# A hybrid attention, expert and state-space block on one core: the opening's loads by two queues, its weight pieces in another order

## The chip, the cores and the metric

The kernel runs on one core of a Trainium2 chip. A core has a matrix engine (TensorE, "PE" in the profile, its weight loads "PEld"), a vector engine (VectorE, "DVE"), an activation engine (ScalarE, "ACT"), a general engine (GpSimd, "POOL") and a queue engine (SyncE, "SP"). Each engine runs its own list of instructions in order, and they wait for one another on semaphores. TensorE writes only to PSUM, which has eight banks; VectorE and ScalarE read them. The metric is the device time of one execution in microseconds (us), taken as the median of some runs.

## The reference, cut to what matters

`x` has 8 batches of 512 tokens by 128 features. Four stages follow one another, each with a layer norm ahead of it and a residual around it:

```python
x = x + attn(_layernorm(x))      # softmax(q k^T) v, then a projection and a bias
x = x + ffn(_layernorm(x))       # 16 experts, the top 4 of each token weighted
x = x + ssm(_layernorm(x))       # Mamba2: projection, convolution, scan, gate, projection
x = x + ffn(_layernorm(x))       # the same experts again
```

Only the opening concerns us: the attention stage's first batches, and the preparation of weights that is woven into them.

## The kernel before, in words

The five engine programs are written out by hand. The attention stage is a skewed loop, `step(i, ...)` for i from -1 to 7 on every engine: step i works on the scores, softmax and values of batch i, on the layer norm and the q and v products of batch i+1, and on the output projection and the expert router of batches i-1 and i-2. The order of the calls inside `step` is the order on that engine; nothing is scheduled at run time.

The loads of the opening are issued by SyncE (lines 285 to 302): batch 0, the rows of `w_qkv`, `w_proj` and `gate_w`, batch 1, the first expert weights `w1_rows`, batches 2 to 7, the second expert weights `w2_rows`, and then smaller things. ScalarE issues six small vectors at its very start (lines 603 to 605).

TensorE first waits for the three attention weights (`w_attn`), then makes the q-k product `a_qk` (line 1522) and three transposes (1523 to 1525), spreads the small vectors over all partitions with a product with ones (line 1527, `prep_ps` 3), and waits until ScalarE has copied all of it out (`prep_sb` 3). Then comes step -1: `xn_turn(0)` transposes the normed batch 0 (line 1540), `q_proj` (1545), a weight piece, `v_proj` (1552), a weight piece.

The weights are prepared in 12 pieces, n = 0 to 11, called as `prep(b, k)` with `PREP = ((0, 2), (2, 5), (7, 5))`: n = 0 and 1 in step -1, n = 2 to 6 in step 0, n = 7 to 11 in step 1. Pieces 0 to 3 are `w1`, four experts each, 4 to 7 are `w2`, and 8 to 11 belong to the state-space stage. In each piece TensorE transposes four blocks into a PSUM bank (line 1614, or 1622 from n = 8 on), ScalarE copies the high part out (677, 680, 685), and VectorE subtracts it to get the low part (1138, 1141, 1147), which frees the bank. Piece 1 uses bank 5, all others bank 7, so TensorE waits with piece n for VectorE's low part of piece n-1 (`prep2_sb`). Bank 5 is also where `pv` puts its result.

In step 0 TensorE's order is piece 2, scores 0 to 2 (line 1533), piece 3, score 3, transposes of the first probabilities (1558), piece 4, and so on. VectorE's order is the statistics of batch 1 (1030, 1033), the maxima of scores 0 and 1 (1045), the norm of batch 1 (`xn_out`, 1039), the low parts of pieces 2 and 3, the maximum of score 2, the low part of piece 4. ScalarE's is the high part of piece 2, `exps` of rows 0 and 1 (618), the high part of piece 3, the copy `pT` of the transposed probabilities (624). Step 1 has the same order with pieces 7 to 11.

Of the kernel before, what the change touches and what calls it, by code (L numbers as in the profile page):

```python
# [10 lines left out]
ACT = mybir.ActivationFunctionType  # L11
# [7 lines left out]
NE = 16  # L19
# [20 lines left out]
def build(nc, x, w_qkv, w_proj, b_proj, W_in, conv_w, conv_b, dt_bias, A_log, Dskip, norm_w, W_out,  # L40
          ffn_scale, gate_w, gate_b, mlp1_w, mlp1_b, mlp2_w, mlp2_b, out):
    with ExitStack() as ctx:
# [17 lines left out]
        ones = sb("ones", [P, P])  # L60
# [127 lines left out]
        def bank(i):  # L188
            return ps[:, i, :]
# [94 lines left out]
        def _(eng):  # L284
            eng.dma_start(X[:, 0, :, :], x[0].rearrange("(p r) d -> p r d", r=NT)).then_inc(x_first, 16)
            eng.dma_start(qkv_rows[:, :, :], w_qkv.rearrange("(m p) d -> p m d", p=P)).then_inc(w_attn, 16)
            eng.dma_start(proj_rows[:, :], w_proj).then_inc(w_attn, 16)
            eng.dma_start(gate_rows[:, :], gate_w).then_inc(w_attn, 16)
            eng.dma_start(X[:, 1, :, :], x[1].rearrange("(p r) d -> p r d", r=NT)).then_inc(x_second, 16)
            eng.dma_start(w1_rows[:, :, :], mlp1_w.rearrange("e (i two) d -> i two e d", two=2)[:, 0]).then_inc(w_one, 16)  # L290
            eng.dma_start(X[:, 2:NB, :, :], x[2:NB].rearrange("b (p r) d -> p b r d", r=NT)).then_inc(x_rest, 16)
# [309 lines left out]
        @block.scalar  # L601
        def _(eng):
            for at, src in ((VB, b_proj), (VG, gate_b), (VDT, dt_bias), (VA, A_log), (VD, Dskip)):
                eng.dma_start(vec_row[0:1, at:at + src.shape[0]], src.rearrange("(a n) -> a n", a=1)).then_inc(w_vecs, 16)
# [5 lines left out]
            eng.activation(vpg[:, :], bank(1)[:, 0:2 * D + NE], ACT.Copy).then_inc(prep_sb, 1)  # L610
            eng.wait_ge(prep_ps, 3)
            eng.activation(vecs[:, 0:VEND], bank(2)[:, 0:VEND], ACT.Copy).then_inc(prep_sb, 1)

# [53 lines left out]
            def prep(b, k):  # L667
                if not isinstance(b, int) or b >= len(PREP) or k >= PREP[b][1]:
                    return
                n = PREP[b][0] + k  # L670
                at = bank(5 if n == 1 else 7)
                quad = n % 4
# [171 lines left out]
            def step(i, odd, first, second, third, fourth):  # L844
                if i == -1:
                    xnT_out(0, 0)
                    q_out(0, 0)
                    prep(0, 0)
                    v_out(0, 0)
                    prep(0, 1)  # L850
                    return
                if fourth:
                    router_t(R1, i - 2, 7)
                if first:
                    prep(i + 1, 0)
                if second:
                    exps(i, 0)
                    exps(i, 1)
                if first:
# [163 lines left out]
        def _(eng):  # L1023
# [104 lines left out]
            def prep(b, k):  # L1128
                if not isinstance(b, int) or b >= len(PREP) or k >= PREP[b][1]:
                    return  # L1130
                n = PREP[b][0] + k
                at = bank(5 if n == 1 else 7)
                quad = n % 4
# [208 lines left out]
            def step(i, odd, first, second, third, fourth):  # L1342
                if first:
                    ln1_stats(i + 1)
                if second:
                    maxes(i, 0)
                    maxes(i, 1)
                if first:
                    xn_out(i + 1)
                    prep(i + 1, 0)  # L1350
                    prep(i + 1, 1)
# [167 lines left out]
        def _(eng):  # L1519
# [5 lines left out]
            eng.transpose(bank(1)[:, 2 * D:2 * D + NE], gate_rows[:, :], ident[0:NE, 0:NE]).then_inc(prep_ps, 1)  # L1525
            eng.wait_ge(w_vecs, 6 * 16)
            eng.matmul(bank(2)[:, 0:VEND], ones[0:1, :], vec_row[0:1, 0:VEND], start=True, stop=True).then_inc(prep_ps, 1)
            eng.wait_ge(prep_sb, 3)

            def scores(b, par, r):  # L1530
                wait(eng, S1["q"], b + 1)
                wait(eng, S1["pT"], NT * (b - 1) + r + 1)
                eng.matmul(bank(r), qT[:, par, r * P:(r + 1) * P], xnT[:, par, :], start=True,
                           stop=True).then_inc(S1["scores"], 1)
# [26 lines left out]
            def pv(b, par, r):  # L1561
                wait(eng, S1["v"], b + 1)
                wait(eng, S1["o"], NT * b)
                wait(eng, S1["pT"], NT * b + r + 1)
                if (b, r) == (0, 0):
                    eng.wait_ge(prep2_sb, 2)
                for t in range(NT):
                    mm = eng.matmul(bank(5)[:, r * D:(r + 1) * D], probsT[:, r, t, :], v[:, par, t, :],
                                    start=(t == 0), stop=(t == NT - 1))
                mm.then_inc(S1["o_ps"], 1)  # L1570
# [29 lines left out]
            def prep(b, k):  # L1600
                if not isinstance(b, int) or b >= len(PREP) or k >= PREP[b][1]:
                    return
                n = PREP[b][0] + k
                at = bank(5 if n == 1 else 7)
                if n == 0:
                    eng.wait_ge(w_one, 16)
                if n == NE // 4:
                    eng.wait_ge(w_ffn, 32)
                if 1 < n <= NE // 2:
                    wait(eng, prep2_sb, n)  # L1610
# [179 lines left out]
            def step(i, odd, first, second, third, fourth):  # L1790
                if i == -1:
                    xn_turn(0)
                    q_proj(0, 0)
                    prep(0, 0)
                    v_proj(0, 0)
                    prep(0, 1)
                    return
                if first:
                    prep(i + 1, 0)
                if second:  # L1800
                    scores(i, odd, 0)
                    scores(i, odd, 1)
                if fourth:
                    router_turn(R1, i - 2, 7, lambda: wait(eng, R1["route"], i - 2))
# [257 lines left out]
```

## Time and profile before

| What | Before |
|---|---|
| Time, median of 3 runs (lowest to highest) | 737.75 us (736.94 to 739.01) |
| Time of the profiled execution | 737.45 us |
| Its span, first to last instruction | 735.7 us |
| TensorE busy | 708.3 us, 96% of the span |
| VectorE, ScalarE, GpSimd busy | 85%, 78%, 32% |
| TensorE's mean granted clock | 0.994 of full speed |

The profiled execution is 1.75 us longer than its span and 0.30 us below the median of the runs. Busy shares are means over the whole span; what an engine waits for in one stretch is read from the timeline, where each line has the start, the duration, the engine, the source line, what is written from what, and in brackets the idle time of the engine before it with what ended that idle time.

### The profile page before, as it was taken

Reading aid. Unit: us, or ns where it says so; the run is one execution under the profiler, and the core shown is the slowest. Engines: PE = TensorE matmul, PEld = TensorE weight load, DVE = VectorE, ACT = ScalarE, POOL = GpSimd, SP = SyncE. Lnnn points to the kernel's source line nnn. Section 1 sums busy time; section 2 is a strip of 40 time slices with the busy share of each in tenths; the row PEclk is TensorE's granted clock in tenths of the full one; section 3 lists DMA queues with packets and bytes.
Section 4 is the critical chain, followed back from the end, with each engine's and each line's share of the span. In section 5 each row is a group of like instructions: output and inputs, shape, how many; then the busy total and the mean of one; then the engine's idle time right before and its main releaser. Section 6 shows DMA issues by size and latency. Waiting matters only on the chain. (4 is left out here: it accounts for less than half of the span.)

```text
span 735.7 us, 13032 instructions
## 1 busy us (share of the span) xinstructions
PE 708.3 (96%) x3800; PEld 577.4 (78%) x3800; DVE 627.9 (85%) x1503; ACT 574.0 (78%) x1095; POOL 239.0 (32%) x389
## 2 busy tenths in 40 slices
PE   5899999999999999988999999999989999999998
PEld 3588778788788877867888888888778887887886
DVE  3568887999999899967789899899869999998996
ACT  3676677988988899765787787787678889888885
POOL 2346455000015000014667667667650000510000
PEclk9999999999999999998999999999999999999999
DMA  8000011655455555300000000000046555555751
GB/s 263 13 1 4 5 37 69 227 181 175 171 187 194 169 175 180 125 0 1 2 1 2 4 4 1 9 4 1 32 146 208 175 204 192 201 188 176 221 194 59
DMA packets 29380, 77.19 MB, mean 105 GB/s; under 512 B 4899, under 2 KB 9726, under 8 KB 29310
## 3 DMA queue, kind: packets, MB, share of 16 engines
q1 hardware_dynamic: 29156, 76.36, 31.0%
q8 instruction: 31, 0.51, 0.3%
q14 instruction: 39, 0.32, 0.1%
q10 hardware_dynamic: 154, 0.00, 0.0%
HBM read 73.73 MB, written 2.62 MB: 104 GB/s over the span
## 5 line engine op out<-in xcount | busy, mean ns | idle before, releaser
L707 ACT ACTIVATE s_ring<-ps,b1T 128x512 f32<-128x512 f32 x256 | 171.7, 689 | 35.9 <-PE ps L1680 34.6
L1163 DVE SCALAR_TENSOR_TENSOR s_ring<-s_ring,top_col,r_all 128x1024 f32<-128x1024 f32 x128 | 165.8, 1296 | 20.3 <-ACT s_ring L707 19.6
L1175 DVE TENSOR_TENSOR s_lo<-s_ring,s_hi 128x1024 fp32r<-128x1024 f32 x126 | 153.6, 1219 | 3.8 <-ACT s_hi L713 3.8
L713 ACT ACTIVATE s_hi<-s_ring 128x1024 fp32r<-128x1024 f32 x128 | 135.1, 1055 | 7.7 <-DVE s_ring L1163 7.0
L1678 PE MATMUL ps<-ffn_hi,w_hi 128*128 128x512 f32 x256 | 103.3, 403 | 0.0
L1654 PE MATMUL ps<-s_hi,w_hi 128*128 128x512 f32 x256 | 101.3, 396 | 0.8 <-DVE s_lo L1175 0.7
L1656 PE MATMUL ps<-s_hi,w_lo 128*128 128x512 f32 x256 | 101.3, 396 | 0.0
L1680 PE MATMUL ps<-ffn_hi,w_lo 128*128 128x512 f32 x256 | 101.1, 395 | 0.0
L1679 PE MATMUL ps<-ffn_lo,w_hi 128*128 128x512 f32 x256 | 101.1, 395 | 0.0
L1655 PE MATMUL ps<-s_lo,w_hi 128*128 128x512 f32 x256 | 100.8, 394 | 0.0
L523 POOL TENSOR_TENSOR ramp<-upto,dt_a 128x512 f32<-128x512 f32 x32 | 33.0, 1043 | 91.7 <-PE ps L1656 80.3
L1654 PEld LDWEIGHTS ps<-s_hi,w_hi 128*128 128x128 f32 x256 | 48.1, 188 | 14.1 <-DVE s_lo L1175 3.1
L1655 PEld LDWEIGHTS ps<-s_lo,w_hi 128*128 128x128 f32 x256 | 48.1, 188 | 11.4
L1680 PEld LDWEIGHTS ps<-ffn_hi,w_lo 128*128 128x128 f32 x256 | 48.0, 187 | 11.3
L1656 PEld LDWEIGHTS ps<-s_hi,w_lo 128*128 128x128 f32 x256 | 48.1, 188 | 11.1
L1678 PEld LDWEIGHTS ps<-ffn_hi,w_hi 128*128 128x128 f32 x256 | 48.2, 188 | 10.2
L1679 PEld LDWEIGHTS ps<-ffn_lo,w_hi 128*128 128x128 f32 x256 | 48.2, 188 | 9.9
L452 POOL TENSOR_TENSOR ffn_lo<-tT,ffn_hi 128x512 fp32r<-128x512 f32 x16 | 22.5, 1405 | 91.3 <-ACT ffn_hi L656 91.3
L432 POOL TENSOR_TENSOR rt_small<-rt_small,mhalf 128x4 f32<-128x4 f32 x32 | 37.7, 1180 | 2.5
L1240 DVE SCALAR_TENSOR_TENSOR conv_acc<-ps,conv_taps,conv_acc 128x511 f32<-128x511 f32 (+2 forms) x48 | 35.0, 742 | 1.5 <-ACT conv_acc L763 1.3
L1911 PEld LDWEIGHTS ps<-xb_tok,gram 128*128 128x128 f32 x256 | 33.8, 196 | 1.8 <-issue 0.4
L432 POOL TENSOR_TENSOR rt_small<-rt_mv,eps 128x4 f32<-128x4 f32 x16 | 7.7, 482 | 83.4 <-DVE rt_mv L1064 82.7
(263 smaller groups left out, 1549.9 us busy)
## 6 DMA issues: line engine op xcount, KB each, us to landing
r_all<-route_dram SPq DMA_DIRECT2D x128, 512.0 KB, 4.0
out_dram<-X SPq DMA_DIRECT2D x7, 256.0 KB, 4.7
X<-in_L_attn_a_x_dram SPq DMA_DIRECT2D x1, 1536.0 KB, 10.7
rows_f<-route_dram SPq DMA_DIRECT2D x48, 32.0 KB, 2.9
w_rows<-in_L_ffn_mlp_w_dram SPq DMA_DIRECT2D x1, 1024.0 KB, 7.1
route_dram<-route_cols SPq DMA_DIRECT2D x64, 8.0 KB, 1.5
X<-in_L_attn_a_x_dram SPq DMA_DIRECT2D x2, 256.0 KB, 3.4
ssm_rows<-in_L_attn_b_W_in_dram SPq DMA_DIRECT2D x1, 384.0 KB
```

What stands on the lines that cost most here:

```text
L432: eng.tensor_tensor(o, a, bb, op).then_inc(R["pool"], 1)
L707: eng.activation(s_ring[q % NR][:, e % 2, :], bank(e % 4), ACT.Silu, bias=b1T[:, e:e + 1], scale=ALPHA).then_inc(F["act"], 1)
L713: eng.activation(s_hi[q % NR][:, :, :], s_ring[q % NR][:, :, :], ACT.Copy).then_inc(F["hi"], 1)
L1163: eng.scalar_tensor_tensor(out=s_ring[q % NR][:, :, :], in0=s_ring[q % NR][:, :, :], scalar=top_col[:, 0:1], in1=r_all[q % NR][:, :, :], o ...
L1175: eng.tensor_tensor(s_lo[q % NR][:, :, :], s_ring[q % NR][:, :, :], s_hi[q % NR][:, :, :].bitcast(F32), ALU.subtract).then_inc(F["lo"], 1)
L1240: eng.scalar_tensor_tensor(out=conv_acc[:, j, s:], in0=bank(7 - k if b else 5 - k)[:, 0:SEQ - s], scalar=conv_taps[:, j, CONV_W - 1 - s:CO ...
L1654: eng.matmul(bank(6), w2_hi[:, e, :], hi, start=False, stop=False)
L1655: eng.matmul(bank(6), w2_hi[:, e, :], lo, start=False, stop=False)
L1656: mm = eng.matmul(bank(6), w2_lo[:, e, :], hi, start=False, stop=(e == NE - 1))
L1678: eng.matmul(bank(e % 4), w1_hi[:, e, :], ffn_hi[:, b, :], start=True, stop=False)
L1679: eng.matmul(bank(e % 4), w1_hi[:, e, :], ffn_lo[:, b, :], start=False, stop=False)
L1680: eng.matmul(bank(e % 4), w1_lo[:, e, :], ffn_hi[:, b, :], start=False, stop=True).then_inc(F["h"], 1)
```

## The change

Four edits, all in the opening:

- SyncE no longer issues the rows of `w_proj` and `gate_w`; ScalarE does, ahead of its six vectors. On SyncE's queue the first expert weights now go ahead of batch 1.
- The product that spreads the vectors moves on TensorE from before `xn_turn(0)` to behind it, and TensorE waits there for two copies of ScalarE instead of three. ScalarE's copy `vecs` moves behind the copy of the transposed batch. The wait for the third copy stands before the first score.
- Piece 3 uses bank 5 as piece 1 does. Pieces 2 and 3 each wait for the piece before the last, and the first `pv` waits for four low parts instead of two.
- In step 0 piece 2 comes behind the first two scores on TensorE, behind the first `exps` on ScalarE, and ahead of `xn_out` on VectorE. In step 1 VectorE does the low part of piece 7 ahead of the first two maxima.

```diff
@@ sync
             eng.dma_start(X[:, 0, :, :], x[0]...).then_inc(x_first, 16)
             eng.dma_start(qkv_rows[:, :, :], w_qkv...).then_inc(w_attn, 16)
-            eng.dma_start(proj_rows[:, :], w_proj).then_inc(w_attn, 16)
-            eng.dma_start(gate_rows[:, :], gate_w).then_inc(w_attn, 16)
+            eng.dma_start(w1_rows[:, :, :], mlp1_w...).then_inc(w_one, 16)
             eng.dma_start(X[:, 1, :, :], x[1]...).then_inc(x_second, 16)
-            eng.dma_start(w1_rows[:, :, :], mlp1_w...).then_inc(w_one, 16)
             eng.dma_start(X[:, 2:NB, :, :], x[2:NB]...).then_inc(x_rest, 16)
@@ scalar
+            eng.dma_start(proj_rows[:, :], w_proj).then_inc(w_attn, 16)
+            eng.dma_start(gate_rows[:, :], gate_w).then_inc(w_attn, 16)
             for at, src in ((VB, b_proj), (VG, gate_b), (VDT, dt_bias), (VA, A_log), (VD, Dskip)):
...
             eng.activation(vpg[:, :], bank(1)[:, 0:2 * D + NE], ACT.Copy).then_inc(prep_sb, 1)
-            eng.wait_ge(prep_ps, 3)
-            eng.activation(vecs[:, 0:VEND], bank(2)[:, 0:VEND], ACT.Copy).then_inc(prep_sb, 1)
@@ scalar, vector and tensor: prep
-                at = bank(5 if n == 1 else 7)
+                at = bank(5 if n in (1, 3) else 7)
@@ scalar: step
                     xnT_out(0, 0)
+                    eng.wait_ge(prep_ps, 3)
+                    eng.activation(vecs[:, 0:VEND], bank(2)[:, 0:VEND], ACT.Copy).then_inc(prep_sb, 1)
                     q_out(0, 0)
...
-                if first:
+                if first and i > 0:
                     prep(i + 1, 0)
                 if second:
                     exps(i, 0)
+                if i == 0:
+                    prep(1, 0)
+                if second:
                     exps(i, 1)
@@ vector: step
                 if first:
                     ln1_stats(i + 1)
+                if i == 1:
+                    prep(2, 0)
                 if second:
                     maxes(i, 0)
                     maxes(i, 1)
+                if i == 0:
+                    prep(1, 0)
                 if first:
                     xn_out(i + 1)
-                    prep(i + 1, 0)
+                    if i != 0 and i != 1:
+                        prep(i + 1, 0)
                     prep(i + 1, 1)
@@ tensor
-            eng.wait_ge(w_vecs, 6 * 16)
-            eng.matmul(bank(2)[:, 0:VEND], ones[0:1, :], vec_row[0:1, 0:VEND], ...).then_inc(prep_ps, 1)
-            eng.wait_ge(prep_sb, 3)
 
             def scores(b, par, r):
+                if (b, r) == (0, 0):
+                    eng.wait_ge(prep_sb, 3)
...
                 if (b, r) == (0, 0):
-                    eng.wait_ge(prep2_sb, 2)
+                    eng.wait_ge(prep2_sb, 4)
@@ tensor: prep
-                if 1 < n <= NE // 2:
+                if n == 2 or n == 3:
+                    wait(eng, prep2_sb, n - 1)
+                elif 1 < n <= NE // 2:
                     wait(eng, prep2_sb, n)
@@ tensor: step
                     xn_turn(0)
+                    eng.wait_ge(w_vecs, 6 * 16)
+                    eng.matmul(bank(2)[:, 0:VEND], ones[0:1, :], vec_row[0:1, 0:VEND], ...).then_inc(prep_ps, 1)
+                    eng.wait_ge(prep_sb, 2)
                     q_proj(0, 0)
...
-                if first:
+                if first and i > 0:
                     prep(i + 1, 0)
                 if second:
                     scores(i, odd, 0)
                     scores(i, odd, 1)
+                if i == 0:
+                    prep(1, 0)
```

## Rows read from the trace of the kernel before

**Rows 1.** Busy time by stretch: length, PE, PEld, DVE, ACT, POOL, clock, DMA, GB/s.

```profile
0.00:48.00 48.00, 35.87 (x219) 27.32 (x219) 23.39 (x76) 24.76 (x58) 15.72 (x35) 1.00 0.35 106
48.00:112.00 64.00, 64.00 (x434) 51.01 (x433) 54.56 (x264) 45.05 (x113) 34.84 (x62) 1.00 0.04 13
```

**Rows 2.** Timeline of PE from 0 to 48 us.

```profile
6.28 0.77 PE L1522 MATMUL ps<-qkv_rows 128*128 128x128 f32 x2 [6.28 <-DMA gate_rows<-in_L_ffn_gate_w_dram]
...
7.54 0.86 PE L1527 MATMUL ps<-vec_row,ones 1*128 1x156 f32 x2
8.79 1.11 PE L1540 MATMUL ps<-ident,xn 128*128 128x128 f32 x4 [0.39 <-ACT vecs L612]
10.59 2.07 PE L1545 MATMUL ps<-xnT,a_qk 128*128 128x512 f32 x2 [0.69 <-ACT xnT L631]
...
16.57 0.66 PE L1614 MATMUL ps<-ident,w_rows 128*128 128x128 f32 x4 [1.46 <-DVE w_lo L1138]
...
21.36 0.66 PE L1614 MATMUL ps<-ident,w_rows 128*128 128x128 f32 x4 [1.55 <-DVE w_lo L1138]
...
23.52 0.63 PE L1614 MATMUL ps<-ident,w_rows 128*128 128x128 f32 x4 [0.21 <-DVE w_lo L1138]
...
26.18 1.02 PE L1545 MATMUL ps<-xnT,a_qk 128*128 128x512 f32 x2
...
36.66 0.66 PE L1622 MATMUL ps<-ident,w_rows 128*128 128x128 f32 x4 [1.55 <-DVE w_lo L1141]
...
39.34 0.60 PE L1622 MATMUL ps<-ident,w_rows 128*128 128x128 f32 x4
...
48.00 1.88 PE L1533 MATMUL ps<-xnT,qT 128*128 128x512 f32 x4
```

**Rows 3.** Timeline of the opening: issues of two loads, VectorE's first work.

```profile
2.50 0.36 ACTq L605 DMA_DIRECT2D scale_col<-in_L_ffn_scale_dram  x1
...
3.63 0.87 DVE L1030 BATCH_NORM_STATS2 ln_st<-X 128x6 f32<-128x128 f32 x4 [1.83 <-DMA X<-in_L_attn_a_x_dram]
3.71 2.90 SPq L291 DMA_DIRECT2D X<-in_L_attn_a_x_dram  x1
```

**Rows 4.** DMA, 5.4 to 5.7 us: ScalarE's queue (packets); an issue (us to landing).

```profile
q10 hardware_dynamic: 11, 0.00, 1.8%
...
X<-in_L_attn_a_x_dram SPq DMA_DIRECT2D x1, 1536.0 KB, 10.7
```

**Rows 5.** Timeline of VectorE and ScalarE, steps -1 and 0.

```profile
6.52 1.12 DVE L1039 TENSOR_SCALAR xn<-X,ln_mv,ln_rs 128x128 f32<-128x128 f32 x4 [1.49 <-POOL ln_rs L460]
...
15.83 0.69 DVE L1138 TENSOR_TENSOR w_lo<-ps,w_hi 128x512 fp32r<-128x512 f32 x1 [0.95 <-ACT w_hi L677]
16.44 0.86 DVE L1030 BATCH_NORM_STATS2 ln_st<-X 128x6 f32<-128x128 f32 x4
17.44 0.38 DVE L1033 BATCH_NORM_AGGREGATE ln_mv<-ln_st 128x2 f32<-128x6 f32 x4
18.13 0.69 DVE L1045 TENSOR_REDUCE neg_max<-ps 128x1 f32<-128x512 f32 x1 [0.31 <-PE ps L1533]
...
18.85 0.69 ACT L618 ACTIVATE probs<-ps,neg_max 128x512 f32<-128x512 f32 x1 [0.99 <-DVE neg_max L1045]
...
19.59 1.11 DVE L1039 TENSOR_SCALAR xn<-X,ln_mv,ln_rs 128x128 f32<-128x128 f32 x4
```

**Rows 6.** Timeline of VectorE and ScalarE, step 1.

```profile
33.69 0.62 ACT L680 ACTIVATE w_hi<-ps 128x512 fp32r<-128x512 f32 x1
...
35.92 0.69 DVE L1141 SCALAR_TENSOR_TENSOR w_lo<-ps,w_hi 128x512 fp32r<-128x512 f32 x1
...
37.98 0.69 DVE L1147 TENSOR_TENSOR tapT<-ps,tapT 128x512 fp32r<-128x512 f32 x1 [1.38 <-ACT tapT L685]
```

**Rows 7.** Timeline of PE: its longest wait.

```profile
333.83 1.12 PE L1715 MATMUL ps<-ident,xn 128*128 128x128 f32 x4 [4.98 <-DVE xn L1215]
```

**Rows 8.** Busy time in a stretch behind it; columns as in rows 1.

```profile
334.00:338.00 4.00, 4.00 (x20) 4.00 (x21) 2.23 (x6) 1.70 (x6) 0.40 (x1) 0.50 0.00 0
```

More of the change, by code:

```diff
@@ L286, in _ @@
             eng.dma_start(qkv_rows[:, :, :], w_qkv.rearrange("(m p) d -> p m d", p=P)).then_inc(w_attn, 16)
-            eng.dma_start(proj_rows[:, :], w_proj).then_inc(w_attn, 16)
-            eng.dma_start(gate_rows[:, :], gate_w).then_inc(w_attn, 16)
+            eng.dma_start(w1_rows[:, :, :], mlp1_w.rearrange("e (i two) d -> i two e d", two=2)[:, 0]).then_inc(w_one, 16)
             eng.dma_start(X[:, 1, :, :], x[1].rearrange("(p r) d -> p r d", r=NT)).then_inc(x_second, 16)
-            eng.dma_start(w1_rows[:, :, :], mlp1_w.rearrange("e (i two) d -> i two e d", two=2)[:, 0]).then_inc(w_one, 16)
             eng.dma_start(X[:, 2:NB, :, :], x[2:NB].rearrange("b (p r) d -> p b r d", r=NT)).then_inc(x_rest, 16)
@@ L1131, in prep @@
                 n = PREP[b][0] + k
-                at = bank(5 if n == 1 else 7)
+                at = bank(5 if n in (1, 3) else 7)
                 quad = n % 4
@@ L1525, in _ @@
             eng.transpose(bank(1)[:, 2 * D:2 * D + NE], gate_rows[:, :], ident[0:NE, 0:NE]).then_inc(prep_ps, 1)
-            eng.wait_ge(w_vecs, 6 * 16)
-            eng.matmul(bank(2)[:, 0:VEND], ones[0:1, :], vec_row[0:1, 0:VEND], start=True, stop=True).then_inc(prep_ps, 1)
-            eng.wait_ge(prep_sb, 3)
             def scores(b, par, r):
+                if (b, r) == (0, 0):
+                    eng.wait_ge(prep_sb, 3)
                 wait(eng, S1["q"], b + 1)
@@ L1603, in prep @@
                 n = PREP[b][0] + k
-                at = bank(5 if n == 1 else 7)
+                at = bank(5 if n in (1, 3) else 7)
                 if n == 0:
@@ L1792, in step @@
                     xn_turn(0)
+                    eng.wait_ge(w_vecs, 6 * 16)
+                    eng.matmul(bank(2)[:, 0:VEND], ones[0:1, :], vec_row[0:1, 0:VEND], start=True,
+                               stop=True).then_inc(prep_ps, 1)
+                    eng.wait_ge(prep_sb, 2)
                     q_proj(0, 0)
```

## The prediction

> **What bounds the kernel now.** I read the page's busy shares first: TensorE is busy 96% of the span, far ahead of the others. Then the busy time by stretch [rows 1]: from 48 to 112 us, steps 2 to 6 of the attention stage, TensorE is busy 64.00 of 64.00 us, and in the 48 us before that only 35.87. So 12.13 us of idle TensorE lie in the stretch that the change touches, and behind it the engine has no gap at all. A microsecond by which step 2 starts earlier is a microsecond by which every engine's work behind it starts earlier, since the waits there are on other engines of the same core and not on a clock of their own. The question is only when the first score of step 2 starts, 48.00 us now [rows 2].
>
> Next the timeline of TensorE [rows 2], for who ends each gap. The 12.13 us are these: 6.28 until `gate_rows` has landed, 0.39 for ScalarE's copy `vecs`, 0.69 for the copy of the transposed batch, and 1.46, 1.55, 0.21 and 1.55 for VectorE's low parts of weight pieces 1, 2, 3 and 7. Four of the seven are the wait of a weight piece for the bank that the piece before it still holds. Last the timelines of the two engines that serve the pieces [rows 5, 6], for why they are late.
>
> **Part 1, the opening.** TensorE turns the normed batch 0 at 8.79, when `vecs` is copied. The batch itself is normed at 6.52 + 1.12 = 7.64 [rows 5]. With the vectors' product behind `xn_turn`, the turn can start some 0.05 us behind that (about the gap from one engine's end to the next one's start throughout), at 7.69: 1.10 us earlier. The matrices must be there: even if `gate_rows` landed no earlier than now, TensorE starts at 6.28 and its product and three transposes are through by 7.54, where the vectors' product now starts [rows 2]. So the move of the two loads to ScalarE is not what gives the 1.10; it makes room for it. The vectors' product moves into the wait for the copy of the turned batch, where TensorE is idle for 0.69 us anyway and the turn's own tail lies; `vecs` is copied while the q product runs, and its next user, the bias on GpSimd, has no one waiting soon. I cost these at nothing: if the cover were gone, it is the 0.86 us of the product.
>
> The loads: batch 0 is what the whole chain starts from; VectorE begins at 3.63, ended by that load [rows 3]. The 64 KB of `w_proj` are now sent at the same time. That is a quarter of the bytes of batch 0 (256 KB); beside it they can delay it by nothing, or by a fourth of the 1.83 us that VectorE waits for it: 0 to 0.46 us, and I take 0.2. The Trainium skill says (DMA: Bandwidth & Descriptors, section Issuing engines are not separate DMA queues) that transfers started by different engines run on the same 16 DMA engines and interleave, so that a second queue saves only issue time. By it the two rows come no sooner for being on another queue, and batch 0 pays; the sum would be the same 1.10 less the 0.2, and no run yet shows it. Batch 1 now lies behind the 1 MB of `w1_rows`. It is wanted at 15.3 us (below). The piece behind it on the same queue, batches 2 to 7, is issued at 3.71 and lands 10.7 us later [rows 3, 4], at 14.4, with all the same bytes ahead of it; so batch 1 is there in any case.
>
> From the turn to the low part of piece 1 every step follows the one before (copy, q product, piece 0, v product, piece 1, high part, low part), so all move by 1.10: the low part of piece 1 from 15.83 to 14.73, done at 15.42 [rows 5].
>
> **Part 2, step 0.** Now piece 2 stands first on TensorE and waits 1.46 us for that low part, until 16.57, and the scores stand behind it [rows 2]. Afterwards the scores follow piece 1 directly, at about 13.9. They are then no longer what VectorE waits for; its own order is. From the low part of piece 1: the statistics of batch 1 start at 15.34 (16.44 less 1.10) and their aggregates, now done at 17.44 + 0.38, at 16.72; the first two maxima at 16.75 and 17.4 (0.69 each, overlapping a little), done at 18.07; the first `exps` at 17.47; and behind its 0.69 on ScalarE the high part of piece 2 at about 18.2, to 18.8 (0.62 for such a copy [rows 6]). VectorE: low part of piece 2 from 18.84 to 19.53, `xn_out` (1.11) to 20.6, low part of piece 3 to 21.2. What is new is that pieces 2 and 3 lie in different banks, so TensorE doesn't wait between them; the one wait that is left is that of piece 4, which asks for the low part of piece 3. It starts at 21.25 instead of 23.52 [rows 2]: 2.27 us earlier, of which part 1 gave 1.10. Before it TensorE idles from about 18.8 on, some 2.4 us, since the scores and the first probabilities are already done. Behind piece 4 the rest of step 0 is a chain that goes through TensorE, ScalarE and VectorE in turn as before, so all of it moves by 2.27. The first `pv` waits for four low parts, which are done at 21.2, while it stands on TensorE behind two more transposes that follow piece 4: nothing.
>
> **Part 3, step 1.** The high part of piece 7 moves from 33.69 to 31.42 and ends at 32.04 [rows 6]. VectorE now does its low part at once, to 32.77, ahead of the maxima, instead of at 35.92 behind the maxima and `xn_out`. This adds a wait: VectorE stands idle from about 30 us for the high part, and behind it are queued the two maxima, for which ScalarE's `exps` wait, and `xn_out`. The maxima run from 32.8 to 34.1, `xn_out` to 35.1. TensorE has piece 8 at 32.9 instead of 36.66, and then score 3 and the first transposes; `exps` at 33.4 and 34.2; the high part of piece 8 at 35.0; its low part from 35.6 to 36.3, where it is now 37.98 to 38.67. Piece 9, which asks for it, starts at 36.3 instead of 39.34 [rows 2]: 3.0 us earlier. So this part adds 0.75, and not the 1.55 that the wait of piece 8 shows; most of that wait goes to piece 9, some 0.9 us of it.
>
> **The sum.** 1.10 + 1.17 + 0.75 = 3.0, less 0.2 for batch 0: 2.8 us at the first score of step 2, and by the rows of steps 2 to 6 at the end. The profiled execution would go from 737.45 to 734.65; it is 0.30 below the median, so that the median goes to 734.95, for which I write 735.0 us.
>
> One cost has no row. The q product takes 2.07 us the first time and 1.02 the second [rows 2], the same shape, with a granted clock of 1.00 in that stretch [rows 1]; TensorE works at about half its rate at first. If it reaches its full rate as soon after its first work as now, this moves along. If it reaches it at the same time of the clock, the v product and piece 1 each run slower for longer, up to 0.6 us lost; if earlier, the q product and piece 0 gain up to 1.5. I take nothing, and keep both ends for the range.
>
> **The rivals.**
>
> (a) The new wait lets the clock fall. Behind the idle of 4.98 us the granted clock is 0.50, which is 1.2 of the 2.4 GHz, and TensorE works at that from 333.83 to 338.00 at least, which costs half of 4.2 us, 2.1, of its work [rows 7, 8]. Behind idle times of 1.46 to 1.55 us the opening shows no such fall. The new idle time ahead of piece 4, 2.4 us, lies between the two, nearer to the short ones. If the clock falls there, at a price of 2.1, the gain is 0.7 and the time 737.0. The Trainium skill (TensorE: Matmul & The Clock Gate, section Why this matters for your kernels) warns of idle gaps between bursts of matmuls for just this reason; the trace agrees with it in the 4.98 us gap.
>
> (b) Batch 0 comes later by as much as the turn would gain, because three loads now run beside each other. Then part 1 gives nothing, parts 2 and 3 stay: 737.75 less 1.7 is 736.0. Against it, the bytes: 64 KB are too few for it.
>
> (c) Slower: the vectors come late. The q product now stands behind TensorE's wait for six vectors. The last of them is sent at 2.50, and the last packets of ScalarE's queue move before 5.7 [rows 3, 4], 3.2 us later. With two loads ahead, taken at 0.5 us of issue each (this one takes 0.36), it is sent at about 3.5, when SyncE's queue is already full of `w1_rows` and the batches. TensorE reaches the wait at 8.5. If the small packets wait behind the large loads until 14.4, the q product starts at 14.5 instead of 9.5, 5.0 later, and the kernel is 2.2 us slower: 739.9. It is slower from a landing at 11.3 on (8.5 + 2.8). Against it: they have their own queue, and at 3.71 the last large load of batches was already issued on the other one while theirs went on until 5.7.
>
> (d) The order of the pieces doesn't matter, because the attention stage behind it takes the gain back: step 2 has another chain as late as TensorE, and TensorE only looks full. Then 737.75. The 64 us without a gap speak against it [rows 1].
>
> **How the numbers follow.** Forecast, 734.2 to 735.7: 0.60. (a) 0.16. (b) 0.12. (c) 0.05. (d) 0.07. A measurement of this kernel can tell about 0.3% from no change, 2.2 us; so faster is below 735.5. Of the forecast nine tenths lie there, and a little of (b): faster 0.57. Slower is (c): 0.05. The rest is 0.38. The range goes from 733.8 (2.8 and most of the 1.5 that an earlier full rate could give) to 737.1, which takes in (a) and (b) and leaves out (c) and (d).
>
> **What would show it.** In the changed kernel: the first turn of batch 0 at about 7.7 to 7.9 us with VectorE's norm as its releaser; the first score at about 14; no idle time of TensorE before piece 2 and 3, and one of about 2.4 us before piece 4, ended by VectorE's `w_lo`, at about 21.3; VectorE idle near 30 to 32 us and piece 8 without a wait of its own; piece 9 at about 36.4 behind an idle time of 0.9; the first score of step 2 at 45.2; no idle time of TensorE from there to 109. Wrong are I and the sum if TensorE waits for the vectors ahead of the q product, if VectorE's first statistics start later than 3.9, or if the granted clock is 0.50 anywhere behind 18 us.

## The result, and the profile after

The changed kernel took 734.57 us (median of 6 runs, 733.82 to 735.45), the kernel before 737.99 beside it (6 runs): a ratio of 0.9952, interval 0.9939 to 0.9965. Run again unaltered, it took 735.94 (12 runs, 734.43 to 738.42) beside 737.59 (17 runs): 0.9974, interval 0.9962 to 0.9987. It is faster both times, by 0.5% and by 0.3%; the median of all 18 runs is 735.43. The forecast of 735.0 lies between the two medians.

Two stretches of the changed kernel's busy times, with the columns of [rows 1]; its profiled execution took 734.29 us, with a span of 732.6:

```profile
0.00:48.00 48.00, 38.83 (x228) 29.19 (x229) 25.57 (x90) 26.37 (x64) 15.72 (x35) 1.00 0.36 106
48.00:112.00 64.00, 64.00 (x448) 52.27 (x447) 53.84 (x256) 43.81 (x109) 37.23 (x67) 1.00 0.04 13
```

TensorE has 2.96 us more work in the same first 48 us, and again no gap behind them. The timeline of TensorE, to hold against [rows 2] and, in its last line, [rows 7]:

```profile
4.72 0.76 PE L1530 MATMUL ps<-qkv_rows 128*128 128x128 f32 x2 [4.72 <-DMA gate_rows<-in_L_ffn_gate_w_dram]
...
7.86 1.12 PE L1547 MATMUL ps<-ident,xn 128*128 128x128 f32 x4 [1.74 <-DVE xn L1042]
8.90 0.88 PE L1803 MATMUL ps<-vec_row,ones 1*128 1x156 f32 x2
9.75 2.05 PE L1552 MATMUL ps<-xnT,a_qk 128*128 128x512 f32 x2
...
12.44 1.73 PE L1559 MATMUL ps<-vpg,xnT 128*128 128x128 f32 x8
14.01 0.60 PE L1623 MATMUL ps<-ident,w_rows 128*128 128x128 f32 x4
...
21.70 0.63 PE L1623 MATMUL ps<-ident,w_rows 128*128 128x128 f32 x4 [2.27 <-DVE w_lo L1141]
...
33.27 0.66 PE L1631 MATMUL ps<-ident,w_rows 128*128 128x128 f32 x4
...
36.56 0.66 PE L1631 MATMUL ps<-ident,w_rows 128*128 128x128 f32 x4 [0.45 <-DVE tapT L1150]
...
331.05 1.11 PE L1724 MATMUL ps<-ident,xn 128*128 128x128 f32 x4 [4.98 <-DVE xn L1218]
```

Of the four waits for low parts in [rows 2] those of pieces 2, 3 and 8 (33.27) are gone; that of piece 4 has grown from 0.21 to 2.27, and piece 9 has a new one of 0.45. The first score of step 2 starts at 45.28, 2.72 earlier. The timeline of VectorE, against [rows 3, 5, 6]:

```profile
3.80 0.87 DVE L1033 BATCH_NORM_STATS2 ln_st<-X 128x6 f32<-128x128 f32 x4 [2.00 <-DMA X<-in_L_attn_a_x_dram]
...
15.33 0.69 DVE L1141 TENSOR_TENSOR w_lo<-ps,w_hi 128x512 fp32r<-128x512 f32 x1 [1.32 <-ACT w_hi L675]
...
32.52 0.69 DVE L1144 SCALAR_TENSOR_TENSOR w_lo<-ps,w_hi 128x512 fp32r<-128x512 f32 x1 [2.22 <-ACT w_hi L678]
33.13 1.28 DVE L1048 TENSOR_REDUCE neg_max<-ps 128x1 f32<-128x512 f32 x2
```

From such rows I cut the span at five events that every version has, and so at the places where the three parts of the prediction begin and end. The terms of a line add up to its span:

- A: VectorE's first statistics (batch 0 has landed)
- B: from there to the low part of piece 1 on VectorE (part 1)
- C: from there to piece 4 on TensorE (part 2)
- D: from there to the first score of step 2 (part 3)
- E: from there to the turn behind the long wait of [rows 7]
- F: from there to the end

| us | A | B | C | D | step 2 starts | E | F |
|---|---|---|---|---|---|---|---|
| before | 3.63 | 12.20 | 7.69 | 24.48 | 48.00 | 285.83 | 401.87 |
| after | 3.80 | 11.53 | 6.37 | 23.58 | 45.28 | 285.77 | 401.55 |
| after, run again | 4.10 | 12.11 | 6.36 | 23.58 | 46.15 | 285.76 | 403.49 |

C and D are the same to 0.01 in both profiles of the changed kernel: 1.32 and 0.90 less than before in the first. B and F are not: what differs between the two executions lies in the opening (0.30 + 0.58) and behind the long wait (1.94).

### The profile page after: what moved, and what is told of

Its sections match the earlier page's. It is cut to its first block and busy times, and to the rows that moved or that the text cites. A ratio compares the mean times of both kernels' runs of the same rounds, so it can differ in the third digit from the quotient of the medians.

```text
span 732.6 us, 13033 instructions
## 1 busy us (share of the span) xinstructions
PE 708.2 (97%) x3800; PEld 577.4 (79%) x3800; DVE 627.1 (86%) x1503; ACT 573.7 (78%) x1095; POOL 235.7 (32%) x389
## 5 line engine op out<-in xcount | busy, mean ns | idle before, releaser
L1926 PE MATMUL ps<-xb_tok,gram 128*128 128x64 f32 x256 | 32.9, 273 | 0.0
```

The costliest lines, as they stand in the source:

```text
L1926: mm = eng.matmul(bank(3)[:, h * HD:(h + 1) * HD], gram[:, c % 2, h, :], xb_tok[:, c % 2, h // 2, (h % 2) * HD:(h % 2 + 1) * HD], start=Fa ...
```

## The experiments

Each was timed in 5 rounds beside the kernel before, and its profile cut in the same way. The columns are as above; the interval is that of the ratio to the kernel before.

| run | median us (n) | interval | A | B | C | D | step 2 | E | F |
|---|---|---|---|---|---|---|---|---|---|
| e2 opening alone | 738.01 (11) | 0.9995 to 1.0013 | 3.89 | 12.65 | 7.69 | 24.47 | 48.70 | 285.76 | 402.64 |
| e3 step 0 alone | 737.22 (11) | 0.9986 to 1.0007 | 3.45 | 12.55 | 6.37 | 26.12 | 48.49 | 285.79 | 402.42 |
| e7 piece 7 alone | 737.17 (11) | 0.9981 to 0.9999 | 3.67 | 13.26 | 7.69 | 23.59 | 48.21 | 285.76 | 401.63 |
| e4 without piece 7 | 736.62 (12) | 0.9982 to 1.0001 | 3.91 | 11.71 | 6.37 | 24.48 | 46.47 | 285.77 | 402.46 |
| e1 loads back | 734.71 (12) | 0.9955 to 0.9981 | 3.40 | 12.07 | 6.36 | 25.12 | 46.95 | 285.73 | 402.82 |
| d1 gap 3.5 | 737.90 (11) | 0.9994 to 1.0012 | 4.13 | 11.28 | 7.66 | 25.23 | 48.30 | 285.82 | 401.68 |
| d2 gap 4.5 | 739.66 (8) | 1.0021 to 1.0042 | 4.25 | 12.60 | 8.67 | 25.23 | 50.75 | 285.77 | 401.38 |
| c2 piece 4 early | 734.85 (6) | 0.9945 to 0.9973 | 3.98 | 12.08 | 4.74 | 24.13 | 44.93 | 285.77 | 402.30 |
| c3 piece 8 in bank 5 | 734.40 (5) | 0.9941 to 0.9969 | 3.92 | 12.47 | 4.74 | 23.79 | 44.92 | 285.77 | 402.21 |
| c4 and loads back | 732.95 (6) | 0.9928 to 0.9957 | 3.55 | 11.33 | 4.74 | 23.79 | 43.41 | 285.74 | 402.05 |
| f1 rows behind vectors | 737.73 (11) | 0.9991 to 1.0010 | 3.54 | 15.68 | 4.74 | 23.79 | 47.75 | 285.82 | 402.13 |

### The three parts by themselves

e2 is the kernel before with the edits of part 1 (the loads, the vectors' product, its wait).

> The kernel before, with the opening's edits alone (loads, the vectors' product behind the first turn). Theory: the turn starts at 7.86 as in the changed kernel, the v product runs slower for longer as there, and the low part of piece 1 starts at 15.33 instead of 15.83; everything behind it moves by these 0.5 us, first score of step 2 at 47.5, and the time is 0.5 us below before. Rival: TensorE's full rate moves along with its first work; then 0.9 us. Rival: the attention stage takes it back; then nothing.

It gains nothing: 738.01, where the kernel before had 738.03 beside it; the 0.5 of the theory missed. C, D and E are as before (7.69, 24.47, 285.76), so it is not the attention stage behind that takes it back. The turn comes 1.11 earlier counted from the statistics, and batch 0 is 0.26 later (A), which leaves 0.85 in the timeline; two things behind the turn take more than that. TensorE in e2:

```profile
7.94 1.12 PE L1539 MATMUL ps<-ident,xn 128*128 128x128 f32 x4 [1.86 <-DVE xn L1039]
9.57 0.88 PE L1793 MATMUL ps<-vec_row,ones 1*128 1x156 f32 x2 [0.51 <-DMA scale_col<-in_L_ffn_scale_dram]
10.38 2.08 PE L1544 MATMUL ps<-xnT,a_qk 128*128 128x512 f32 x2
12.25 1.06 PE L1613 MATMUL ps<-ident,w_rows 128*128 128x128 f32 x4
13.10 1.92 PE L1551 MATMUL ps<-vpg,xnT 128*128 128x128 f32 x8
14.81 1.06 PE L1613 MATMUL ps<-ident,w_rows 128*128 128x128 f32 x4
```

TensorE waits 0.51 for the last of the vectors. And the v product takes 1.92 and piece 1 1.06, where they took 1.36 and 0.60 in the profile of before: TensorE reaches its full rate later (at full rate, as in step 0, a v product takes 1.06 and a piece 0.60 to 0.66). That this comes from the edits is not shown: e3 and e7, whose openings are those of the kernel before, have 1.91 and 1.06 too. The v product and piece 1 in e7, then in f1 (below), where the same work comes some 3 us later:

```profile
13.49 1.91 PE L1555 MATMUL ps<-vpg,xnT 128*128 128x128 f32 x8
15.20 1.06 PE L1617 MATMUL ps<-ident,w_rows 128*128 128x128 f32 x4
```

```profile
16.51 1.55 PE L1559 MATMUL ps<-vpg,xnT 128*128 128x128 f32 x8
17.90 0.60 PE L1625 MATMUL ps<-ident,w_rows 128*128 128x128 f32 x4
```

From the start of the q product to the low part of piece 1 the 14 profiles take 5.24 to 6.16 us. The shortest is that of the kernel before; e3 and e7, with the same opening, have 6.15.

e3 has the edits of step 0 alone:

```diff
@@ prep: piece 3 in bank 5, pieces 2 and 3 wait for the piece before the last
-                at = bank(5 if n == 1 else 7)
+                at = bank(5 if n in (1, 3) else 7)
@@ step 0: piece 2 behind the first two scores, behind the first exps, ahead of xn_out
```

> The kernel before, with the edits of step 0 alone (piece 3 in bank 5, piece 2 behind the first two scores, its low part ahead of the norm of batch 1). Theory: the low part of piece 1 stays at 15.83, the scores start at 15.0, piece 4 starts at 22.35 instead of 23.52 behind an idle time of 2.3 us, and the first score of step 2 comes at 46.8: 1.17 us below before. Rival: nothing of it reaches step 2.

C falls by 1.32, as in the changed kernel. The median is 0.81 lower (737.22 against 738.03), of an expected 1.17, and its interval still holds no change at all. In this profile D is 1.64 longer than before, so that step 2 starts at 48.49 and not at the expected 46.8: the granted clock is 0.59 and 0.55 in the windows from 22 to 26 us, behind the new idle time of 2.11:

```profile
22.37 1.09 PE L1622 MATMUL ps<-ident,w_rows 128*128 128x128 f32 x4 [2.11 <-DVE w_lo L1141]
```

Three of its 11 runs lie at 738.44 to 738.99, the profiled one among them, and the others at 736.02 to 737.64.

e7 has the low part of piece 7 ahead of the maxima and nothing else; e4 is the changed kernel without that.

```diff
@@ vector: step (e7; e4 takes it out of the changed kernel)
+                if i == 1:
+                    prep(2, 0)
                 if second:
                     maxes(i, 0)
```

> The kernel before with only the low part of piece 7 ahead of the maxima of step 1. Theory (part 3 gives what the chain of step 1 gives, 0.75 by the prediction and 0.9 by the kernel without it): piece 8 without a wait of its own, piece 9 with one of 0.5 to 0.9, first score of step 2 0.6 to 0.9 us earlier than in the kernel before, 47.1 to 47.4; median 0.6 to 0.9 under that of the kernel before. Rival (part 3 works only where step 0's pieces stand in the new order, as otherwise the bank is held longer and piece 9 takes the whole of the 1.55): less than 0.3.

> The changed kernel, with VectorE's low part of piece 7 behind the maxima and the norm again. Theory: piece 8 waits 1.5 us again and is at 34.8, but piece 9 then waits hardly at all, at 37.3 to 37.5 instead of 36.56; the first score of step 2 at 46.0 to 46.2, and the time 0.75 us above the changed kernel's. Rival: the whole 1.55 us of the wait of piece 8 come back. Rival: nothing does, since the wait only moved from piece 8 to piece 9.

D is 23.58 or 23.59 with this edit and 24.48 without it, on either base: 0.9. TensorE in e4, where piece 8 has its old wait, and then in e7, where that wait is gone and the lesser one of piece 9 is left:

```profile
35.12 0.66 PE L1629 MATMUL ps<-ident,w_rows 128*128 128x128 f32 x4 [1.55 <-DVE w_lo L1144]
```

```profile
36.20 0.66 PE L1625 MATMUL ps<-ident,w_rows 128*128 128x128 f32 x4
...
39.49 0.66 PE L1625 MATMUL ps<-ident,w_rows 128*128 128x128 f32 x4 [0.44 <-DVE tapT L1147]
```

The medians agree within their scatter: e7 is 0.59 under the kernel before (737.76 beside it), e4 1.19 above the changed kernel's 735.43. In e7's profile step 2 starts no earlier than before, at 48.21, since its B is 1.06 longer; only the cut shows the gain.

### The changed kernel again

> The changed kernel once more, unaltered, beside the next three on one chip. Theory: the idle time of 2.3 us ahead of piece 4 sometimes lets the clock fall and sometimes not. In two experiments before (loads back; step 0 alone) it fell to 0.50 there, and some of their executions took 2 us more at a mean clock of 0.992 to 0.993. Then some of these executions are at about 734.3 (clock 0.995 or more) and a fifth to a half of them about 2 us above (clock 0.992 to 0.993). Rival: it is a matter of those two kernels, and all of these are at 733.8 to 735.5.

The median is 1.4 above that of the first 6 runs, and the runs reach from 734.43 to 738.42, so the rival's 735.5 is exceeded. The theory is not shown either: the profiled execution is one of the longer ones (737.09, mean clock 0.993), and behind its idle time of 2.26 ahead of piece 4 the clock did not fall. Against the first profile (734.29) step 2 starts 0.87 later: batch 0 is at 4.10, the v product took 1.91 and piece 1 1.06. The rest of the difference is behind the long wait. Windows of the changed kernel there, first the first profile, then this one (length, PE busy, granted clock, DMA share, GB/s):

```profile
331.00:335.00 4.00, 3.95 (x20) 0.54 0.00 0
335.00:339.00 4.00, 4.00 (x27) 1.00 0.01 4
```

```profile
331.00:335.00 4.00, 3.09 (x15) 0.50 0.00 0
335.00:339.00 4.00, 4.00 (x18) 0.50 0.00 0
339.00:341.00 2.00, 2.00 (x10) 0.82 0.00 0
```

Both turn batches behind a wait of 4.98; from that turn on the clock stays at 0.50 for 3.7 us in one and for 7.8 in the other, and that is the 1.94 in F. Over the 14 profiles the stretch at 0.50 is 3.3 to 7.8 us long and F runs from 401.38 to 403.49; F less half of that stretch is 399.5 to 399.8 in all of them. The length has no order by the edits, and the work is the same. I take it as chance; it is the largest source of scatter that I found within one kernel.

### The new idle time and the clock

c2 lets TensorE have piece 4 earlier. Piece 4 is in bank 7, which piece 2 leaves, and piece 3 is in bank 5, so it need only wait for three low parts and not for four:

```diff
-                if n == 2 or n == 3:
+                if n in (2, 3, 4):
                     wait(eng, prep2_sb, n - 1)
```

> The changed kernel; piece 4 waits for three low parts instead of four (its bank 7 is free when piece 2's low part is done). Theory: piece 4 starts at 20.0 instead of 21.7 behind an idle time below 0.9 us, step 1 starts 1.1 us earlier, the clock never falls there, and the times are 733.2, without executions 2 us above. Rival: the load of w2 is not there yet at 20; then piece 4 waits for a DMA and gains less. Rival: VectorE's norm of batch 1, done at 20.95, and then the maximum of score 2 hold the step; then step 1 starts within 0.3 us of the changed kernel's.

```profile
20.80 0.63 PE L1623 MATMUL ps<-ident,w_rows 128*128 128x128 f32 x4 [0.59 <-DVE w_lo L1141]
```

The idle time falls from 2.27 to 0.59 and C by 1.63. D gives back 0.55: TensorE stops for 0.24 ahead of the first `pv`, which still asks for the low part of piece 3 (done at 22.27, `pv` at 22.42; the profile names no releaser), and for 0.17 ahead of piece 5, for the low part of piece 4. The gain of 1.1 ahead of step 1 is the expected one; the median, 734.85, is 1.1 below that of the changed kernel beside it, and not at the expected 733.2. Its six runs lie between 732.92 and 735.29, without any near 737.

d1 and d2 go the other way: piece 4 of the changed kernel also waits for GpSimd's late constants, or for its first tap table.

```diff
                 if n == NE // 4:
                     eng.wait_ge(w_ffn, 32)
+                    eng.wait_ge(consts_late, N_LATE)   # d1; in d2: eng.wait_ge(taps_ready, 1)
```

> The changed kernel, in which piece 4 on TensorE also waits for the last late constants of GpSimd; by the profile of the changed kernel it then starts about 1.25 us later, behind an idle time of about 3.5 us instead of 2.27. Theory (the idle time ahead of piece 4 sets in how many executions the clock falls there): nearly all executions run with the fallen clock, granted clock 0.50 to 0.75 in the windows from 23 to 27 us, which adds 1.7 to 2.0 to the 1.25: some 3 us over the changed kernel, about 738.0 median. Rival (the clock's fall there has nothing to do with the length of the gap): the wait costs its length alone, granted clock 1.00 in those windows of the profile, about 736.2 median, with the same scatter as the changed kernel.

> The changed kernel, in which piece 4 also waits for the first tap table of GpSimd: it starts about 2.2 us later, behind an idle time of about 4.5 us. Theory: the clock falls in all executions, granted clock 0.50 for some 4 us behind the gap, as it is behind the 4.98 us gap at 334 us; 2.2 plus 1.7 to 2.1, about 738.9 to 739.2 median. Rival: 2.2 alone, 737.1 median and granted clock 1.00 behind the gap.

The windows of TensorE (length, PE busy, granted clock, DMA share, GB/s) in e1, whose idle time before piece 4 was 2.22, then d1 (3.57), then d2 (4.58):

```profile
22.00:24.00 2.00, 2.00 (x11) 0.50 0.00 0
24.00:26.00 2.00, 2.00 (x15) 0.74 0.00 0
```

```profile
24.00:26.00 2.00, 2.00 (x12) 0.50 0.00 0
26.00:28.00 2.00, 2.00 (x10) 0.67 0.03 8
```

```profile
26.00:28.00 2.00, 2.00 (x11) 0.50 0.00 0
28.00:30.00 2.00, 2.00 (x14) 0.70 0.00 0
```

The fall costs 1.54 in e1 (D 25.12 against 23.58), 1.64 in e3 (26.12 against 24.48), 1.65 in d1 and d2. Both medians go by the theory that the gap's length decides: d1 is 2.5 above the changed kernel's 735.43, d2 4.2, where the added waits alone are 1.3 and 2.3; d1 is at the expected 738.0, d2 0.5 above its expected range. The clock in each is read from one profile. With an idle time of 2.1 to 2.3 the clock fell in two profiles of five (e1, e3; not in the two of the changed kernel, nor in e4); with 0.6 in none of four (c2, c3, c4, f1); with 3.6 and 4.6 in both.

### The loads

e1 is the changed kernel with both rows back on SyncE's queue and batch 1 ahead of the FFN rows again.

> The changed kernel, with the six opening loads on the queue and in the order of before; all other edits stay. Theory: the move of the loads gives nothing by itself. gate_rows lands near 6.2 us again, TensorE starts at 6.3 instead of 4.7, and the first turn of batch 0 still waits only for VectorE's norm, at 7.7 (0.17 earlier than in the changed kernel, as w_proj no longer lies beside batch 0). Piece 4 at 21.5 to 21.7, the time within 0.3 us of the changed kernel's. Rival: the loads are what freed the opening; then the turn starts at 8.5 or later, piece 4 at 22.4 or later, and the kernel is 0.8 to 1.6 us slower than the changed one.

The median is 734.71, 0.7 under the changed kernel's 735.43, but its interval overlaps both of the changed kernel's, so these runs don't tell the two apart. Its profile shows an execution with the fallen clock. Batch 0 is there at 3.40, and the turn of it at 7.45 and not at the rival's 8.5 or later, so the loads are not what freed the opening.

c3 adds to c2 that piece 8 uses bank 5, so that pieces 8 and 9 each wait for the piece before the last; c4 is c3 with the loads of e1.

```diff
-                at = bank(5 if n in (1, 3) else 7)
+                at = bank(5 if n in (1, 3, 8) else 7)
@@ tensor: prep, from piece 8 on
-                elif 1 < n <= NE // 2:
+                elif 1 < n < NE // 2:
                     wait(eng, prep2_sb, n)
...
-                    wait(eng, prep3_sb, j)
+                    wait(eng, prep2_sb, NE // 2 - 1 + j)
+                    if j == 0:
+                        eng.wait_ge(S1["o"], NT)
@@ tensor: pv of batch 1
+                if (b, r) == (1, 0):
+                    eng.wait_ge(prep3_sb, 1)
```

> The one before, and piece 8 in bank 5, so that piece 9 waits for the low part of piece 7 only. Theory: piece 9's wait of 0.45 us goes and nothing takes its place; 0.4 us below the one before. Rival: piece 10 or the first pv of batch 1 take the wait over; then the same time as the one before.

> The one before, with the opening loads on the queue and in the order of the kernel before. Theory: the load move only costs; the first turn starts 0.4 us earlier, and the vectors are there in every execution (with the move they were late in two of three profiles, by 0.4 and 0.5 us). 0.4 to 0.9 us below the one before. Rival: w1 then lands too late for piece 0, which waits for a DMA; then 0 or slower.

c3 shortens D by 0.34 against c2; what is left of the wait of piece 9 is 0.24, on piece 10. c4 is 1.45 faster than c3 in the median, where 0.4 to 0.9 was expected, and is the fastest version: 732.95, a ratio of 0.9943 to the kernel before, with five of six runs between 732.78 and 733.19. The runs are few and the two intervals overlap. In the profiles step 2 starts 1.51 earlier: 0.37 of it is batch 0, 0.77 the vectors, and 0.36 TensorE's first full rate, which differs as much between profiles with one and the same opening. The opening of TensorE in c3, then in c4:

```profile
7.98 1.11 PE L1547 MATMUL ps<-ident,xn 128*128 128x128 f32 x4 [1.84 <-DVE xn L1042]
9.83 0.88 PE L1807 MATMUL ps<-vec_row,ones 1*128 1x156 f32 x2 [0.74 <-DMA scale_col<-in_L_ffn_scale_dram]
```

```profile
5.88 0.77 PE L1530 MATMUL ps<-qkv_rows 128*128 128x128 f32 x2 [5.88 <-DMA gate_rows<-in_L_ffn_gate_w_dram]
...
7.60 1.11 PE L1547 MATMUL ps<-ident,xn 128*128 128x128 f32 x4 [0.32 <-DVE xn L1042]
8.65 0.89 PE L1807 MATMUL ps<-vec_row,ones 1*128 1x156 f32 x2
```

In c4 `gate_rows` lands later, and no one minds, as TensorE still has to wait 0.32 for the norm. f1 asks which part of the move costs: it is c3 with the two rows on ScalarE's queue, but behind the six vectors.

```diff
-            eng.dma_start(proj_rows[:, :], w_proj).then_inc(w_attn, 16)
-            eng.dma_start(gate_rows[:, :], gate_w).then_inc(w_attn, 16)
             for at, src in ((VB, b_proj), (VG, gate_b), (VDT, dt_bias), (VA, A_log), (VD, Dskip)):
...
             eng.dma_start(scale_col[:, :], ffn_scale...).then_inc(w_vecs, 16)
+            eng.dma_start(proj_rows[:, :], w_proj).then_inc(w_attn, 16)
+            eng.dma_start(gate_rows[:, :], gate_w).then_inc(w_attn, 16)
```

> The kernel of c3 with the two rows on ScalarE's queue behind the six vectors instead of ahead of them; SyncE's queue stays as in c3, with the FFN rows ahead of batch 1. The profiles with the rows on ScalarE have VectorE's first statistics at 3.80 to 4.25, those with the rows on SyncE at 3.40 to 3.67. Theory (the rows cost by what they run beside and ahead of): w_proj is now sent at about 2.9, when most of batch 0 has moved, and the vectors as in the kernel before; first statistics at 3.4 to 3.7, no wait of TensorE for the vectors, the turn of batch 0 at 7.5 to 7.9, with the first product perhaps later, as gate_rows comes later; median 733.0 to 733.7. Rival (the cost comes from the FFN rows, which are sent 1.5 us earlier and fill the DMA engines from 3 us on): first statistics still at 3.8 to 4.2, the vectors still late in some executions; median 734.0 to 734.7.

Both sizes were wrong: the median is 737.73, and the whole gain of c3 is gone. The timeline of f1 says why:

```profile
3.38 0.45 ACTq L605 DMA_DIRECT2D gate_rows<-in_L_ffn_gate_w_dram  x1
3.54 0.87 DVE L1033 BATCH_NORM_STATS2 ln_st<-X 128x6 f32<-128x128 f32 x4 [1.74 <-DMA X<-in_L_attn_a_x_dram]
...
10.59 0.76 PE L1530 MATMUL ps<-qkv_rows 128*128 128x128 f32 x2 [10.59 <-DMA gate_rows<-in_L_ffn_gate_w_dram]
```

Batch 0 is early again (3.54, in this one profile) although the FFN rows still go early, so it was the two rows, 64 of their 72 KB `w_proj`, that delayed it. But `gate_rows`, 8 KB sent at 3.38, is there only at 10.59, 7.2 us later. Sent at 1.24 in the changed kernel it took 3.5, sent at 2.23 in e1 3.3. From 4 to 5 us the profile of f1 has no packet of ScalarE's queue at all, and 361 of SyncE's. In c3 it was the vectors on that queue that came late, sent at 3.49 and waited for until 9.83. Whether it is the later issue or the earlier FFN rows that costs them this was not run apart.

## Why the prediction was right, and where not

**The sum.** Predicted 1.10 + 1.17 + 0.75 less 0.2, which is 2.8 at step 2; the first profile shows 0.67 + 1.32 + 0.90 less 0.17, which is 2.72. The total holds because misses of both signs cancel, and that is luck: parts 2 and 3 alone are 2.22, and the median of all 18 runs is 2.2 to 2.6 below the two medians of the kernel before (737.59 and 737.99).

**Part 1 is the step that failed**, in size and in one claim of it. Right: the turn is 1.10 earlier counted from VectorE's first statistics, 4.06 against 5.16, and 4.05 or 4.06 in all ten profiles of the new order in which it waits for the norm. The 5.16 is less firm: e3 and e7, with the old order, have 4.60 and 5.30, as `gate_rows` landed at 5.54 and 6.47 there and not at 6.28, so the 1.10 is 0.55 to 1.25 by the luck of that load. Right too: the move of the loads does not give it, since e1 and c4 have it without.

Wrong: "so all move by 1.10". In the first profile only 0.67 of it arrives at the low part of piece 1, and hardly any in the second (B 12.11 against 12.20). From the turn to the low part it is 7.47 against 7.04, 0.43 lost, and 8.06 in the second, 1.02 lost. Of this 0.09 and 0.11 are the vectors' product between the turn and the q product, which I had costed at nothing; the rest, 0.34 and 0.91, is TensorE's full rate, for which I took nothing with 0.6 lost as the bound, which the second profile exceeds. But the 5.24 us that I measured against (q product to low part, before) is the shortest of 14 profiles: the term is chance, old order or new, and neither moves along with the work to the tenth nor stands at a fixed time, as f1 shows, where TensorE first ran at full rate behind 16.5 us.

Batch 0 I took 0.2 later: the eight profiles with the rows first on ScalarE's queue have it at 3.80 to 4.25, mean 4.00, the five with the rows on SyncE's at 3.40 to 3.67, mean 3.54. That is 0.46, the upper end of my bound. On the whole part 1 gives about nothing (e2). The move of the vectors' product without that of the loads ran only together with parts 2 and 3 (e1, c4). Of the signs that I had named for being wrong, statistics later than 3.9, a clock of 0.50 behind 18 us, and a wait for the vectors, the opening and step 0 of the first profile have none; six of the other seven profiles with the rows first on ScalarE's queue have the first, e1, e3, d1 and d2 the second, e2, e4, c3 and d2 the third.

The Trainium skill says (DMA: Bandwidth & Descriptors, section Issuing engines are not separate DMA queues) that transfers of different issuing engines share the 16 DMA engines, and that starting them from several engines saves only the time of issuing. The profiles agree with the first: batch 0 is 0.46 later with the rows beside it. My own step from it, that the rows would come no sooner, is wrong: `gate_rows` is sent 1.0 earlier, which is time of issuing, and lands at 4.72 against 6.28 (5.54 to 6.47 in the five profiles with the rows on SyncE's queue).

**Parts 2 and 3** are right in mechanism and a little small. The wait of piece 4 is the one that is left, at 2.27 for 2.4; part 2 is 1.32 and not 1.17, which all five profiles with that edit and no other wait at piece 4 repeat. Part 3 is 0.90 and not 0.75; piece 9 keeps 0.45 of wait and not 0.9.

**The passage to the end**: E is 285.73 to 285.83 in all 14 profiles, whenever step 2 starts, so rival (d) falls. F is 0.32 shorter in the profile of after than in that of before, by the chance of the clock behind the long wait; the prediction had no term for that, and it is worth up to 2.1 between two executions.

**Rival (a)** is real, as a share of executions. The clock falls behind an idle time like the new one in two of five profiles, at a price of 1.5 to 1.65 and not 2.1. It did not fall in the changed kernel's two profiles, and whether it falls in any of its other runs is not to be seen without a profile. My sentence that the 2.4 us lie "nearer to the short ones" was no argument: behind 2.11 and 2.22 us it fell, behind 2.26 and 2.27 it did not. **Rival (b)** has its cause (0.46 of the 1.10), not its size. **Rival (c)** has its mechanism: I expected the vectors at some 6.7; where TensorE waited for them they were there at 9.5 to 10.3, in four of eight profiles, at a price of 0.37 to 0.84. It needed 2.8, and f1 shows a load of that queue that comes late enough to take a whole gain back.

## What to carry to other kernels

Cut the traces of two versions at events that both have, and compare the stretches: here 1.32 and 0.90 repeat to 0.01, while the medians scatter by more than either. Of a dependent chain at the start, ask of each link whether it moves with the work: here competing loads did not, and TensorE's first full rate came with a scatter of its own, so that one profile of either kernel does not price such a link. A small load that is needed early is best sent ahead of the large ones; in c3 and f1 a second queue was no way round that. And when several waits are made into one, keep what is left short, as c2 does, before counting the gain.

## What the runs showed of the hardware that I had not expected

- The granted clock fell to 0.50 behind idle times of TensorE of only 2.1 and 2.2 us, but not each time (two profiles of five), and cost 1.5 to 1.65 us.
- Behind one and the same idle time of 4.98 us TensorE stayed at the clock of 0.50 for 3.7 us in one execution and for 7.8 in another of the same kernel; over the 14 profiles (3.3 to 7.8) this alone spreads the span by 2.1 us.
- TensorE's first full rate came early enough for piece 1 to take 0.60 or 0.63 in eight of the 14 profiles and too late in six (1.06), with a granted clock of 1.00 in these windows throughout. From the q product to the low part of piece 1 the eight take 5.24 to 5.78 us, the six 6.13 to 6.16. Both kinds occur with the old opening and with the new one; what sets it stays open.
- An 8 KB load took 3.3 us when sent at 2.2 us (e1) and 7.2 us when sent at 3.4 (f1), while another queue's large loads were moving.
